# Selective-scan recurrences in groups of 32 channels by 4 states: input product made time-major, delta replicated by 32 SBUF transfers per unit

## The chip, the cores and the metric

The kernel is one program on 1 core of a Trainium2 chip. The metric is device time in microseconds (us) of one execution. The granted TensorE clock is given as a share of 2.4 GHz: 1.00 is 2.4 GHz and 0.50 is 1.2 GHz.

## The reference, cut to what matters

Eight sequences of 1024 steps by 128 channels go through a forward and a backward selective-scan block, a gated mixture of the two, a normalisation with residual, and then a mixture of eight experts. The block, for each direction (256 inner channels, 16 states, rank 64, 4 taps):

```python
xp = silu(causal_dw_conv(xp, conv_w, conv_b))
dbl = xp @ W_xproj
dt, Bm, Cm = dbl[..., :R], dbl[..., R:R + N], dbl[..., R + N:]
delta = softplus(dt @ W_dt + b_dt)
A = -exp(A_log)
dA = exp(delta[..., None] * A)
dBx = delta[..., None] * Bm[:, :, None, :] * xp[..., None]
h = dAt * h + dBxt            # for each step, 256 channels x 16 states
y = einsum('bdn,bn->bd', h, ct) + xp * Dp
y = y * silu(z)
```

## The kernel before, in words

The program has a recurrence phase (`mamba`) and an expert phase (`experts`, not touched). In the recurrence phase a row (one of 8 sequences) is cut into four **units**: a direction and 512 steps (forward first and second half, backward second and first half). A unit's 256 x 16 = 4096 recurrences are cut into 32 **groups** of 128 recurrences, one per partition. One group of one unit is a **slot**; 128 slots make a row, 1024 the phase. Slot s of VectorE is one `tensor_tensor_scan` over 512 steps (L946), and the other work is written around it by hand, at fixed slots, on each engine.

A group before is 8 channels by all 16 states. Four things are made for it:

- **delta**, replicated over the states: ScalarE and VectorE or GpSimd split delta into two parts (`dhi`, `dlo`: L681, L921, L464), SyncE stacks them with 8 transfers a unit (`stackD`, L357), and TensorE selects 128 rows from the stack with a one-pass product (L1161) into one of three PSUM buffers `D`. ScalarE takes exp(negA * delta) in place (L696).
- **u = delta * x** likewise: `uhi`, `ulo` (L686, L471), 8 transfers, a selection into `U` (L1171). VectorE multiplies it by B, which lies replicated in `Brep` (L931), into `dbx`.
- the **scan** of `D` and `dbx` into a ring of eight `hs` buffers (L946).
- the **output**: GpSimd multiplies two groups at once by the replicated C (L488, and in units 0 and 2 of a row it first copies the last column as carry, L484), and TensorE sums over states, four groups in four column tiles of 32 (L1183). VectorE then adds D * x (L956) and multiplies by silu(z) (L959).

The inputs of unit n + 1 are prepared beside the scans of unit n: the convolution as products with shifted weights (L1102), tanh for silu, the products for dt, B and C (L1122, L1132, L1141), softplus as Abs, Relu, Exp, Ln and a residue (L653 to L675, L449, L909, L914; a table load at L751 and one at L772), and z (L1116). Once a row come the layer norm, the gated sum and the turns (L1081, L990, L996). Prologue lines are L573, L878 and L1075; L1695 is of the expert phase.

Semaphores alone order the engines. What binds the ring of decays and of inputs is written as waits:

```python
pe.wait_ge(h_ready.sem, h_ready.at(b, before + 1))       # replicate_delta: D buffer free
dve.wait_ge(reduced.sem, reduced.at(b, (s - HRING) // 4 + 1))   # scan: hs buffer free
pool.wait_ge(h_ready.sem, h_ready.at(b, s + 2))          # two_groups: both scans done
```

Of the kernel before, what the change touches and what calls it, by code (L numbers as in the profile page):

```python
# [23 lines left out]
F32 = mybir.dt.float32  # L24
# [12 lines left out]
CPG = P // NS  # L37
GPH = P // CPG
GROUPS = NH * GPH
# [3 lines left out]
HRING, XRING, DRING = 8, 8, 3  # L43
# [32 lines left out]
def group_of(g):  # L76


    half, j = divmod(g, GPH)
    tile, r = j % 4, j // 4  # L80
    jj = 4 * tile + r
    return half, jj, jj % 8, 2 * half + jj // 8, tile, r

SHIFT = GROUPS + 9
DECAY_BUFFER = [(s + SLOTS) % DRING if s < SHIFT else s % DRING for s in range(SLOTS)]


def decay_buffer(s):

    own = DECAY_BUFFER[s]
    return own, max(e for e in range(s - 2 * DRING, s) if DECAY_BUFFER[e % SLOTS] == own)

AHEAD = [0] * 14 + [1, 2, 3, 4, 4, 3, 2, 1] + [0] * 10


def inputs_made(s):

    return range(s + 1 + AHEAD[(s - 1) % GROUPS], s + 2 + AHEAD[s % GROUPS])


# [20 lines left out]
STACK_DMAS = 4 * 16  # L127
LOADS = 21 * 16
PREP_DVE = 39

# [5 lines left out]
def mamba(nc, ctx, ident, cols, mhalf, x, ln_w, ln_b, W_in, b_in, conv_w, conv_b, W_xproj, W_dt,  # L136
# [10 lines left out]

    rows = sb("rows", [P, P])
    sel = sb("sel", [P, 8, P], F32R)
    red = sb("red", [P, 4, 32])  # L150
# [8 lines left out]
    Wdtx = sb("Wdtx", [P, 2, NH, RANK])  # L159
    Wbc = sb("Wbc", [P, 2, NH, 2, P])  # L160
# [4 lines left out]
    halfD = sb("halfD", [P, 4])  # L165
    halfbg = sb("halfbg", [P, 1])
# [30 lines left out]
    dbx = sb("dbx", [P, XRING, CH])  # L197
# [24 lines left out]
    made = {n: sig(n, 0) for n in ("ident_made", "masks_made", "cols_made", "bias_mm", "prep_dve",  # L222
                                   "rows_T", "zeros_made", "a_made", "half_made")}

# [5 lines left out]

    dstack_loaded = [sig(f"dstack{h}_loaded", UNITS * STACK_DMAS) for h in range(NH)]
    ustack_loaded = [sig(f"ustack{h}_loaded", UNITS * STACK_DMAS) for h in range(NH)]
# [15 lines left out]
    dt_mm = sig("dt_mm", UNITS)  # L248
    dt_ready = sig("dt_ready", UNITS)
    b_mm = sig("b_mm", UNITS)  # L250
    b_ready = sig("b_ready", UNITS)
    c_mm = sig("c_mm", UNITS)
    c_ready = sig("c_ready", UNITS)
# [10 lines left out]
    dhi_ready = sig("dhi_ready", UNITS * NH)  # L264
    dlo_ready = [sig(f"dlo{h}_ready", UNITS) for h in range(NH)]
    u_ready = sig("u_ready", UNITS * NH)
    uhi_ready = sig("uhi_ready", UNITS * NH)
    ulo_ready = sig("ulo_ready", UNITS * NH)
    drep_ready = sig("drep_ready", SLOTS)
    urep_ready = sig("urep_ready", SLOTS)  # L270
    da_ready = sig("da_ready", SLOTS)
    dbx_ready = sig("dbx_ready", SLOTS)
    h_ready = sig("h_ready", SLOTS)
    carry_saved = sig("carry_saved", GROUPS)
    hc_ready = sig("hc_ready", SLOTS // 2)
    reduced = sig("reduced", SLOTS // 4)
    yd_ready = sig("yd_ready", UNITS * NH)
# [23 lines left out]

    block = ctx.enter_context(nc.Block())
# [3 lines left out]
    def _(sp):  # L306
# [12 lines left out]
        load(rows[C_A:C_A + 2 * GROUPS, :], A_log.rearrange("d (g c) n -> (d g) (c n)", c=CPG))  # L319
# [20 lines left out]
        def stacks(b, u, half):  # L340


            sp.wait_ge(drep_ready.sem, drep_ready.at(b, GROUPS * (u - 1) + GPH * (half + 1)))
            sp.sem_inc(sp_ticks.sem, 1)
            sp.wait_ge(urep_ready.sem, urep_ready.at(b, GROUPS * (u - 1) + GPH * (half + 1)))
            sp.sem_inc(sp_ticks.sem, 1)
            k = NH * u + half + 1
            for hi, lo, hi_ready, lo_ready, made_lo, stack, signal in (
                    (dhi, dlo, dhi_ready, dlo_ready[half], u + 1, stackD, dstack_loaded[half]),
                    (uhi, ulo, uhi_ready, ulo_ready, k, stackU, ustack_loaded[half])):  # L350
                sp.wait_ge(hi_ready.sem, hi_ready.at(b, k))
                sp.sem_inc(sp_ticks.sem, 1)
                sp.wait_ge(lo_ready.sem, lo_ready.at(b, made_lo))
                sp.sem_inc(sp_ticks.sem, 1)
                for a in range(2):
                    for level, part in enumerate((hi, lo)):
                        sp.dma_start(stack[64 * level:64 * level + 64, 2 * half + a, :].bitcast(F32),  # L357
                                     part[64 * a:64 * a + 64, half, :].bitcast(F32)) \
                            .then_inc(signal.sem, 16)
# [4 lines left out]
        def store_x3(b):  # L364
            sp.wait_ge(x3_ready.sem, x3_ready.at(b, 1))
            sp.sem_inc(sp_ticks.sem, 1)
            sp.dma_start(dram_row(x3_rows, b), x3[:, :, :]).then_inc(x3_stored.sem, 16)
            sp.wait_ge(x3_stored.sem, x3_stored.at(b, 16))
            sp.sem_inc(sp_ticks.sem, 1)

        def row(b, next_row, last_end):
            for u in range(UNITS):
                stacks(b, u, 1)
                if u == 1 and next_row:
                    load_x(b + 1)
                if u == 2 and last_end:
                    load_residual(b - 1)
                if u < UNITS - 1:
                    stacks(b, u + 1, 0)
                elif next_row:  # L380
                    stacks(b + 1, 0, 0)
                if u == 3 and last_end:
                    store_x3(b - 1)

        stacks(0, 0, 0)
        row(0, True, False)
        with nc.sync.Fori(1, ROWS - 1) as b:
            row(b, True, True)
        row(ROWS - 1, False, True)
        load_residual(ROWS - 1)  # L390
        store_x3(ROWS - 1)

    @block.gpsimd
    def _(pool):
        nc.gpsimd.memset(ident[:, :], 0.0).then_inc(made["zeros_made"].sem, 1)
        nc.gpsimd.memset(sel_f, 0.0).then_inc(made["zeros_made"].sem, 1)
        nc.gpsimd.memset(red[:, :, :], 1.0).then_inc(made["zeros_made"].sem, 1)
# [3 lines left out]
        pool.wait_ge(made["zeros_made"].sem, 6)  # L401
# [3 lines left out]
        s4 = sel_f.rearrange("p k (d n) -> p k d n", n=NS)  # L405
        for i, base in enumerate((0, -64)):
            nc.gpsimd.affine_select(out=s4, in_=s4, compare_op=ALU.not_equal, fill=1.0, base=base,
                                    pattern=[[-CPG, 8], [-1, CPG], [0, NS]], channel_multiplier=1) \
                .then_inc(made["masks_made"].sem, 1)
            pool.wait_ge(made["masks_made"].sem, i + 1)  # L410
# [1643 lines left out]
```

## Time and profile before

| | |
|---|---|
| three runs | 2981.59, 2985.71, 2988.47 us, median 2985.71 |
| profiled execution | 2984.4 us, span 2982.6 us |
| busy over the span | DVE 2582.1 (87%), PE 2246.6 (75%), POOL 2010.7 (67%), ACT 1536.2 (52%) |
| granted TensorE clock, mean | 0.875 |

A span is the time from the first to the last instruction. Busy time is the time in which an engine executes at least one instruction; issuing a transfer or waiting is not busy. DVE is VectorE, ACT is ScalarE, POOL is GpSimd, PE is TensorE, SPq is the queue of SyncE, which issues transfers. A line number is that of the source above. A four-byte product of TensorE shows as two records, a transpose as one.

### The profile page before, as it was taken

What the parts mean: (1) busy time and instruction counts of PE and PEld (TensorE: products, weight loads), DVE (VectorE), ACT (ScalarE), POOL (GpSimd) and SP (SyncE); (2) the same over time, 40 slices, a digit from 0 to 9 for tenths busy, and PEclk for the clock granted to TensorE, in tenths of its full rate; (3) what the DMA queues carried; (4) which work ended last, traced back from release to release, by engine and by line L of the source; (5) the groups of instructions that cost most, each with busy time, mean ns of one, the idle gap of its engine ahead of it and who ended that gap; (6) DMA issues with size and microseconds to landing.
All of it is one profiled execution on the core that took longest, in us unless ns stands there. A gap on an engine that the chain in (4) does not pass through costs nothing. (4 is left out here: it accounts for less than half of the span.)

```text
span 2982.6 us, 35840 instructions
## 1 busy us (share of the span) xinstructions
PE 2246.6 (75%) x8313; PEld 1080.2 (36%) x8313; DVE 2582.1 (87%) x3968; ACT 1536.2 (52%) x2698; POOL 2010.7 (67%) x1538
## 2 busy tenths in 40 slices
PE   4878888788878787777788878878887732899940
PEld 2333333333333333333333323333332232799930
DVE  3999999999999999999999999999999664455753
ACT  4556555555555555555555655565555201456631
POOL 2867767767776676768676767676767337463776
PEclk9989898989998899899898989898988655899975
DMA  6111111111111111111111111111111045676842
GB/s 217 42 37 29 29 36 36 29 36 35 36 28 37 36 42 29 38 39 39 36 30 36 36 36 29 36 42 32 41 31 34 14 119 179 231 256 232 259 125 65
DMA packets 126367, 204.92 MB, mean 69 GB/s; under 512 B 18189, under 2 KB 60425, under 8 KB 125833
## 3 DMA queue, kind: packets, MB, share of 16 engines
q1 hardware_dynamic: 117704, 173.71, 20.7%
q0 software_dynamic: 8192, 16.79, 2.0%
q10 hardware_dynamic: 256, 12.06, 1.2%
q8 instruction: 74, 1.21, 0.2%
q14 instruction: 141, 1.15, 0.1%
HBM read 98.67 MB, written 48.78 MB: 49 GB/s over the span
## 5 line engine op out<-in xcount | busy, mean ns | idle before, releaser
L488 POOL TENSOR_TENSOR hs<-hs,Crep 128x1024 f32<-128x1024 f32 x512 | 1238.9, 2421 | 352.5 <-DVE hs L946 331.3
L696 ACT ACTIVATE D<-D,negA 128x512 f32<-128x512 f32 x1024 | 674.0, 660 | 768.0 <-PE D L1161 751.7
L1171 PE MATMUL U<-stackU,sel 128*128 128x512 f32 x1024 | 638.6, 628 | 138.8 <-DVE dbx L931 117.0
L1161 PE MATMUL D<-stackD,sel 128*128 128x512 f32 x1024 | 507.3, 495 | 301.4 <-DVE hs L946 298.7
L931 DVE TENSOR_TENSOR dbx<-U,Brep 128x512 f32<-128x512 f32 x1024 | 679.8, 671 | 36.4 <-PE U L1171 36.0
L946 DVE TENSOR_TENSOR_SCAN hs<-D,carry,dbx 128x512 f32<-128x512 f32 x512 | 650.0, 1273 | 18.5 <-PE Y L1183 18.2
L946 DVE TENSOR_TENSOR_SCAN hs<-D,dbx 128x512 f32<-128x512 f32 x512 | 618.5, 1211 | 5.1 <-PE Y L1183 4.4
L1171 PEld LDWEIGHTS U<-stackU,sel 128*128 128x128 f32 x1024 | 208.2, 203 | 698.5 <-DVE dbx L931 463.5
L1161 PEld LDWEIGHTS D<-stackD,sel 128*128 128x128 f32 x1024 | 210.7, 206 | 622.3 <-DVE hs L946 578.5
L1183 PE MATMUL Y<-hs,red 128*32 128x512 f32 x2048 | 312.2, 681 | 3.7 <-POOL hs L488 3.7
L1102 PE MATMUL W<-x2T,Wk 128*128 128x512 f32 x512 | 263.4, 619 | 5.0 <-DVE Wk L881 5.0
L2001 PEld LDWEIGHTS Ob<-wbuf,hT 128*128 128x128 f32 x1472 | 192.0, 191 | 17.7 <-issue 1.9
L2001 PE MATMUL Ob<-wbuf,hT 128*128 128x128 f32 x1472 | 193.6, 275 | 1.1 <-ACT hT L1679 1.1
L449 POOL TENSOR_TENSOR w1p<-ex,w1p 128x512 f32<-128x512 f32 x64 | 81.6, 1275 | 157.4 <-ACT w1p L668 153.8
L484 POOL COPY carry<-hs 128x2 f32<-128x2 f32 x256 | 63.6, 248 | 173.1 <-DVE hs L946 173.0
L1991 PE MATMUL Hb<-xhi,w1s 128*128 128x512 f32 x368 | 160.8, 438 | 0.0
L1581 POOL DMA_INDIRECT xg_scratch<-xln,slot x128 | 128.5, 1004 | 43.4 <-issue 36.0
L1607 POOL DMA_INDIRECT ya<-yg_scratch,slot x128 | 128.7, 1006 | 36.9 <-issue 36.9
L1860 DVE TENSOR_TENSOR Ob<-Ob,wbuf 128x512 f32<-128x512 f32 x46 | 32.1, 699 | 109.3 <-PE Ob L2001 109.3
L1102 PEld LDWEIGHTS W<-x2T,Wk 128*128 128x128 f32 x512 | 102.1, 201 | 56.1 <-issue 37.1
L681 ACT ACTIVATE dhi<-lg 128x512 fp32r<-128x512 f32 x64 | 40.3, 630 | 152.8 <-DVE lg L914 152.7
L1679 ACT ACTIVATE hT<-Hb,wbuf 128x512 f32<-128x512 f32 x184 | 116.1, 683 | 0.0
(202 smaller groups left out, 3194.1 us busy)
## 6 DMA issues: line engine op xcount, KB each, us to landing
w1s<-w1tab_scratch SPq DMA_DIRECT2D x46, 512.0 KB, 3.8
wbuf<-wtab_scratch SPq DMA_DIRECT2D x46, 450.0 KB, 4.5
stackD<-dhi SPq DMA_DIRECT2D x128, 128.0 KB, 2.3
stackD<-dlo SPq DMA_DIRECT2D x128, 128.0 KB, 2.4
stackU<-uhi SPq DMA_DIRECT2D x128, 128.0 KB, 2.3
stackU<-ulo SPq DMA_DIRECT2D x128, 128.0 KB, 2.4
xtile<-xg_scratch SPq DMA_DIRECT2D x46, 256.0 KB, 2.8
yg_scratch<-ytile SPq DMA_DIRECT2D x46, 256.0 KB, 2.4
```

The source lines that it names most:

```text
L488: nc.gpsimd.tensor_tensor(h, h, Crep[:, u % 2:u % 2 + 1, :].to_broadcast([P, 2, CH]), ALU.mult) \
L696: nc.scalar.activation(D[:, k, :], D[:, k, :], ACT.Exp, scale=negA[:, at:at + 1]) \
L931: nc.vector.tensor_tensor(dbx[:, s % XRING, :], U[:, s % 2, :], Brep[:, u % 2, :], ALU.mult) \
L946: nc.vector.tensor_tensor_scan(directed(hs[:, s % HRING, :], d), directed(D[:, decay_buffer(s)[0], :], d), directed(dbx[:, s % XRING, :], ...
L1102: product = nc.tensor.matmul(W[:, half, :], Wk[:, d, k, P * half:P * half + P], x2T[:, at:at + CH], start=(k == 0), stop=(k == TAPS - 1))
L1161: nc.tensor.matmul(D[:, to, :], sel[:, k, :], stackD[:, q, :], start=True, stop=True) \
L1171: nc.tensor.matmul(U[:, s % 2, :], sel[:, k, :], stackU[:, q, :], start=True, stop=True) \
L1183: last = nc.tensor.matmul(Y[32 * tile:32 * tile + 32, :], red[:, r, :], hs[:, s % HRING, :], start=(r == 0), stop=(r == 3))
L1581: nc.gpsimd.indirect_dma_start(out=xg[b], out_offset=bass.IndirectOffsetOnAxis(slot[:, b, k, t:t + 1], 0), in_=xln[:, b, t, :], in_offset= ...
L1607: nc.gpsimd.indirect_dma_start(out=ya[:, c % NF, k, j, :], out_offset=None, in_=yg[b], in_offset=bass.IndirectOffsetOnAxis(slot[:, b, k, t ...
L1991: last = nc.tensor.matmul(Hb[:, n % HB, :], w, xx[:, g % 2, :], start=(m == 0), stop=(m == 2))
L2001: last = nc.tensor.matmul(Ob[:, q, j, :], hT[:, n % HB, P * j:P * j + P], wbuf[:, k, E_W2 + DM * f:E_W2 + DM * f + DM], start=(f == 0 and ...
```

## The change

A group is now 32 channels by 4 states. Groups run in four rounds of eight (`ROUNDS`, `RSLOTS`): a round has four states and all 256 channels.

- **delta**: the 32 channels of a group are 32 rows of `lg`, and they are copied four times with transfers within SBUF, 16 for each half of the channels, 32 a unit, 64 KB each (`spread_delta`). `Drep` has 8 buffers for the 8 groups of a round, and every round reads them anew. `decay` writes exp into one of four SBUF buffers `da`.
- **u * B**: u is turned to time-major by TensorE (`turn_u`) and taken to `uT` by ScalarE. There B is a scalar per partition (`BT`), and each product covers 256 channels of 128 steps and one state. Of the 64 products a unit, ScalarE makes 48 and VectorE 16 (`times_b`, `TD` = 1), into the double buffer `uB`. Four transposes per slot bring a group back into a PSUM buffer `bb`, one of four (`turn_back`). The VectorE product per slot (`scan_input`) is gone, and so are the splits, the stacks and the selections.
- **C**: goes through DRAM (`store_c`) and comes back with four broadcasts a round (`spread_c`).
- **D * x**: a product on TensorE (`skip`) that starts the sum in `Y`, which now has a buffer for each half; gating is one VectorE operation.
- dt, B and C come from one product (`product_dbl`), and the preparation of a unit is spread over 40 slots, by one clock (`step`) on each engine.
- The decay rates are laid out by 16 small products at the start; the row's work is the same, at other slots.

The core of the diff:

```diff
-HRING, XRING, DRING = 8, 8, 3
+HRING = 8
...
+DEEP = 4
+ROUNDS = NS // 4
+RSLOTS = GROUPS // ROUNDS
+FIRST, LAST = -72, 124
+TD = 1
+DSPREAD = 16 * 16
...
-        def stacks(b, u, half):
...
+        def spread_c(b, u, r):
+            if r == 0:
+                sp.wait_ge(c_stored.sem, c_stored.at(b, 16 * (u + 1)))
+                sp.sem_inc(sp_ticks.sem, 1)
+            sp.wait_ge(hc_ready.sem, hc_ready.at(b, (GROUPS * (u - 1) + RSLOTS * (r + 1)) // 2))
             sp.sem_inc(sp_ticks.sem, 1)
...
+            for n in range(4):
+                at = 4 * r + n
+                sp.dma_start(Crep[32 * n:32 * n + 32, r, :], cR[u % 2, at:at + 1, :].to_broadcast([32, CH])) \
+                    .then_inc(crep_loaded[r].sem, 16)
+
+        def spread_delta(b, u, half):
+            sp.wait_ge(delta_ready.sem, delta_ready.at(b, NH * u + half + 1))
+            sp.sem_inc(sp_ticks.sem, 1)
+            sp.wait_ge(da_ready.sem, da_ready.at(b, GROUPS * u - 4 + 4 * half))
+            sp.sem_inc(sp_ticks.sem, 1)
+            for q in range(4):
+                for n in range(4):
+                    sp.dma_start(Drep[32 * n:32 * n + 32, 4 * half + q, :], lg[32 * q:32 * q + 32, half, :]) \
+                        .then_inc(drep_loaded[half].sem, 16)
...
+        def step(b, s, before, after):
+            unit, whole, slot = clock(b, s, before, after)
+            for half in range(NH):
+                if at := unit(-6 + 4 * half):
+                    spread_delta(*at, half)
+            if at := unit(-28):
+                store_c(*at)
+            for r in range(ROUNDS):
+                if at := unit(-22 + RSLOTS * r):
+                    spread_c(*at, r)
...
+                if at := unit(-21 + half):
+                    softplus_residue(*at, half)
+                if at := unit(-18 + 2 * half):
+                    make_u(*at, half)
...
+        def times_b(b, u, r, k):
+
+            t, n = divmod(k, 4 - TD)
...
+            nc.scalar.activation(uB[:, r % 2, t, :, 32 * n:32 * n + 32],
+                                 uT[:, u % 2, t, :].rearrange("p (g c) -> p g c", c=32), ACT.Copy,
+                                 scale=BT[:, u % 2, t, 4 * r + n:4 * r + n + 1]).then_inc(uba_ready.sem, 1)
...
-            act.wait_ge(drep_ready.sem, drep_ready.at(b, s + 1))
-            nc.scalar.activation(D[:, k, :], D[:, k, :], ACT.Exp, scale=negA[:, at:at + 1]) \
...
+            if g in (0, 4):
+                act.wait_ge(drep_loaded[g // 4].sem, drep_loaded[g // 4].at(b, DSPREAD * (u + 1)))
+            act.wait_ge(h_ready.sem, h_ready.at(b, s - DEEP + 1))
+            nc.scalar.activation(da[:, s % DEEP, :], Drep[:, k, :], ACT.Exp, scale=negA[:, at:at + 1]) \
                 .then_inc(da_ready.sem, 1)
...
+            if at := slot(-2):
+                decay(*at)
+            for r in range(ROUNDS):
+                for i in range(6):
+                    if at := unit(RSLOTS * r - 9 + i):
+                        per = 4 * (4 - TD)
+                        for k in range(per * i // 6, per * (i + 1) // 6):
+                            times_b(*at, r, k)
...
-            nc.vector.tensor_tensor(dbx[:, s % XRING, :], U[:, s % 2, :], Brep[:, u % 2, :], ALU.mult) \
-                .then_inc(dbx_ready.sem, 1)
+        def times_b(b, u, r, k):
+
+            t, n = divmod(k, TD)
+            n += 4 - TD
...
+            nc.vector.tensor_scalar(uB[:, r % 2, t, :, 32 * n:32 * n + 32],
+                                    uT[:, u % 2, t, :].rearrange("p (g c) -> p g c", c=32),
+                                    BT[:, u % 2, t, 4 * r + n:4 * r + n + 1], None, ALU.mult).then_inc(ubd_ready.sem, 1)
...
-            nc.vector.scalar_tensor_tensor(Y[:, :], xp2[:, u % 2, half, :], halfD[:, 2 * d + half:2 * d + half + 1],
-                                           Y[:, :], ALU.mult, ALU.add).then_inc(yd_ready.sem, 1)
...
+            if 0 <= s < SLOTS:
+                scan(b, s)
+            for r in range(ROUNDS):
+                for i in range(4):
+                    if at := unit(RSLOTS * r - 8 + i):
+                        for k in range(TD * i, TD * (i + 1)):
+                            times_b(*at, r, k)
...
+        def turn_back(b, s):
+
+            u, g = divmod(s, GROUPS)
+            r, k = divmod(g, RSLOTS)
+            if k == 0:
+                pe.wait_ge(uba_ready.sem, uba_ready.at(b, 4 * (4 - TD) * (ROUNDS * u + r + 1)))
+                pe.wait_ge(ubd_ready.sem, ubd_ready.at(b, 4 * TD * (ROUNDS * u + r + 1)))
+            pe.wait_ge(h_ready.sem, h_ready.at(b, s - DEEP + 1))
+            for t in range(4):
+                last = nc.tensor.transpose(bb[:, s % DEEP, P * t:P * t + P], uB[:, r % 2, t, k, :], ident[:, :])
+            last.then_inc(b_made.sem, 1)
```

## Rows read from the trace of the kernel before

**Rows 1.** The scans: least/median/largest ns, first and last start us.

```profile
L946 DVE TENSOR_TENSOR_SCAN hs<-D,dbx x512: 1196/1211/1225, 71.1 to 2285.7; 128x512 f32<-128x512 f32 x171
L946 DVE TENSOR_TENSOR_SCAN hs<-D,carry,dbx x512: 1256/1273/1284, 135.1 to 2355.7; 128x512 f32<-128x512 f32 x171
```

**Rows 2.** Busy time of each engine in a stretch of the phase.

```profile
core 0: us, PE busy (x) PEld busy (x) DVE busy (x) ACT busy (x) POOL busy (x), PEclk, DMA share, GB/s
1000.00:1600.00 600.00, 480.67 (x1517) 189.70 (x1515) 580.10 (x725) 335.08 (x510) 423.27 (x282) 0.91 0.15 36
```

**Rows 3.** VectorE groups: count, busy us, mean ns, idle before, releaser.

```profile
L931 DVE TENSOR_TENSOR dbx<-U,Brep 128x512 f32<-128x512 f32 x1024 | 679.8, 671 | 36.4 <-PE U L1171 36.0
...
L914 DVE TENSOR_TENSOR lg<-lg,w1p 128x512 f32<-128x512 f32 x64 | 104.5, 1633 | 0.0
L909 DVE TENSOR_TENSOR lg<-lg,rl 128x1024 f32<-128x1024 f32 x32 | 68.8, 2149 | 11.2 <-ACT lg L675 11.2
```

**Rows 4.** Timeline of VectorE and POOL: start us, duration us, operation, count.

```profile
1032.46 5.65 POOL L488 TENSOR_TENSOR hs<-hs,Crep 128x1024 f32<-128x1024 f32 x2
1032.93 2.97 DVE L909 TENSOR_TENSOR lg<-lg,rl 128x1024 f32<-128x1024 f32 x1
...
1159.13 2.36 POOL L488 TENSOR_TENSOR hs<-hs,Crep 128x1024 f32<-128x1024 f32 x1 [2.29 <-DVE hs L946]
...
1160.75 1.09 DVE L990 TENSOR_SCALAR tok<-tok,mvG,rsG 128x128 f32<-128x128 f32 x2
```

**Rows 5.** Two TENSOR_SCALAR groups of VectorE, columns as in the first.

```profile
L990 DVE TENSOR_SCALAR tok<-tok,mvG,rsG x64: 311/336/840, 579.9 to 2392.5; 128x128 f32<-128x128 f32 x64
...
L878 DVE TENSOR_SCALAR Wz<-hs,cols x2: 353/354/355, 25.3 to 28.8; 128x256 f32<-128x256 f32 x2
```

**Rows 6.** Groups of POOL, columns as for VectorE.

```profile
L488 POOL TENSOR_TENSOR hs<-hs,Crep 128x1024 f32<-128x1024 f32 x512 | 1238.9, 2421 | 352.5 <-DVE hs L946 331.3
...
L484 POOL COPY carry<-hs 128x2 f32<-128x2 f32 x256 | 63.6, 248 | 173.1 <-DVE hs L946 173.0
```

**Rows 7.** Groups of ACT, columns as for VectorE.

```profile
L696 ACT ACTIVATE D<-D,negA 128x512 f32<-128x512 f32 x1024 | 674.0, 660 | 768.0 <-PE D L1161 751.7
...
L751 ACT ACT_TABLE_LOAD x31 | 39.8, 1283 | 0.6
...
L664 ACT ACTIVATE w1p<-ex,ones 128x1024 f32<-128x1024 f32 x32 | 36.5, 1139 | 0.0
...
L1695 ACT ACTIVATE ya<-ya,gw 128x128 f32<-128x128 f32 x64 | 20.4, 391 | 95.1 <-DMA ya<-yg_scratch,slot 95.0
```

**Rows 8.** Timeline of ACT: four scaled copies in a row.

```profile
2755.85 1.28 ACT L1695 ACTIVATE ya<-ya,gw 128x128 f32<-128x128 f32 x4
```

**Rows 9.** Timeline of PE: transposes and long products at either clock.

```profile
25.38 1.94 PE L1081 MATMUL W<-ident,tok 128*128 128x128 f32 x8 [5.72 <-ACT tok L601]
...
553.59 1.09 PE L1081 MATMUL W<-ident,a 128*128 128x128 f32 x8
...
1009.85 1.97 PE L1122 MATMUL W<-xp,Wdtx 128*64 128x512 f32 x2
...
1033.65 1.02 PE L1141 MATMUL W<-xp,Wbc 128*128 128x512 f32 x2
```

**Rows 10.** Busy time in a stretch of the expert phase.

```profile
2410.00:2430.00 20.00, 15.88 (x74) 15.01 (x73) 16.20 (x132) 4.18 (x7) 5.71 (x9) 0.50 0.50 148
```

**Rows 11.** The reduction on PE, columns as for VectorE.

```profile
L1183 PE MATMUL Y<-hs,red 128*32 128x512 f32 x2048 | 312.2, 681 | 3.7 <-POOL hs L488 3.7
```

**Rows 12.** Timeline of SyncE's queue: two issues behind others.

```profile
1043.63 0.59 SPq L357 DMA_DIRECT2D stackD<-dlo  x1
1044.27 0.59 SPq L357 DMA_DIRECT2D stackD<-dhi  x1
```

**Rows 13.** Transfers: KB each, median us from issue to landing.

```profile
stackD<-dhi SPq DMA_DIRECT2D x128, 128.0 KB, 2.3
```

**Rows 14.** Timeline of the prologue: small products on PE.

```profile
16.09 3.58 PE L1075 MATMUL W<-cols,hs 128*128 128x1 f32 x16 [0.36 <-ACT cols L553]
```

More of the change, by code:

```diff
@@ L300, in dram_row, with clock, unit, whole @@
         return view[b] if isinstance(b, int) else view[bass.ds(b, 1), :, :, :].rearrange("o p t d -> (o p) t d")
+    def clock(b, s, before, after):
+        def unit(rel):
+            u, r = divmod(s - rel, GROUPS)
+            if r or u < -UNITS or u >= 2 * UNITS:
+                return None
+            if u < 0:
+                return (b - 1, u + UNITS) if before else None
+            if u >= UNITS:
+                return (b + 1, u - UNITS) if after else None
+            return b, u
+        def whole(rel):
+            k, r = divmod(s - rel, SLOTS)
+            if r or (k < 0 and not before) or (k > 0 and not after) or abs(k) > 1:
+                return None
+            return b if k == 0 else b + 1 if k > 0 else b - 1
+        def slot(rel):
+            n = s - rel
+            if n < 0 or (n >= SLOTS and not after):
+                return None
+            return (b, n) if n < SLOTS else (b + 1, n - SLOTS)
+        return unit, whole, slot
     block = ctx.enter_context(nc.Block())
@@ L536, in _, with step @@
-        rstds_in(0)
-        for half in range(NH):
-            softplus_residue(0, 0, half)
-        make_u(0, 0, 0)
-        low_u(0, 0, 0)
-        row(0, True, False)
-        with nc.gpsimd.Fori(1, ROWS - 1) as b:
-            row(b, True, True)
-        row(ROWS - 1, False, True)
-        for c in range(NCH):
-            sum_directions(ROWS - 1, c)
-        rstds_gated(ROWS - 1)
+        def step(b, s, before, after):
+            unit, whole, slot = clock(b, s, before, after)
+            for half in range(NH):
+                if at := unit(-21 + half):
+                    softplus_residue(*at, half)
+                if at := unit(-18 + 2 * half):
+                    make_u(*at, half)
+            for c in range(NCH):
+                if (row := whole(147 + GROUPS * c)) is not None:
+                    sum_directions(row, c)
+            if (row := whole(-71)) is not None:
+                rstds_in(row)
+            if (row := whole(223)) is not None:
+                rstds_gated(row)
+            if 0 <= s < SLOTS and s % 2 == 1:
+                two_groups(b, s - 1)
@@ L550, in _ @@
+        for s in range(FIRST, SLOTS):
+            step(0, s, False, True)
+        with nc.gpsimd.Fori(1, ROWS - 1) as b:
+            for s in range(SLOTS):
+                step(b, s, True, True)
+        for s in range(SLOTS + LAST):
+            step(ROWS - 1, s, True, False)
     @block.scalar
@@ L821, in _ @@
+        for s in range(FIRST, -40):
+            step(0, s, False, True)
+        act.wait_ge(made["prep_dve"].sem, PREP_DVE)
+        for s in range(-40, SLOTS):
+            step(0, s, False, True)
+        with nc.scalar.Fori(1, ROWS - 1) as b:
+            for s in range(SLOTS):
+                step(b, s, True, True)
+        for s in range(SLOTS + LAST):
+            step(ROWS - 1, s, True, False)
         act.wait_ge(padded.sem, 2 * BATCHES * 16)
@@ L827, in _, with done @@
         count = [0]
-        def step(instruction):
+        def done(instruction):
             instruction.then_inc(prep, 1)
@@ L1067, in _ @@
+        for s in range(FIRST, SLOTS):
+            step(0, s, False, True)
+        with nc.vector.Fori(1, ROWS - 1) as b:
+            for s in range(SLOTS):
+                step(b, s, True, True)
+        for s in range(SLOTS + LAST):
+            step(ROWS - 1, s, True, False)
     @block.tensor
```

859 lines of the change are left out of this document (328 added, 531 removed).

## The prediction

> **What bounds the kernel now.** The scans come first: the two forms of the scan say where the recurrence phase lies. It begins at 71.1 us and its last scan starts at 2355.7 [rows 1]; 1024 scans make 32 units (a direction, 512 steps, 32 groups each), so a unit takes 71.4 us. The row's closing work at its end and the expert phase behind it (from some 2400 to 2982.6) are not touched by the change.
>
> Next, the busy times of a stretch in the middle [rows 2]: in 600 us VectorE (DVE) is busy 580.1, PE 480.7, GpSimd (POOL) 423.3, ScalarE (ACT) 335.1. For a unit that is 69.0, 57.2, 50.4 and 39.9 us. VectorE is the bound, with 2.4 us idle a unit; what any other engine does is hidden as long as it is not late. Its groups [rows 3] show two things. The product that makes the scan's input costs as much as half the scan, once per slot (a slot is one group of one unit): 0.671 us in the record, about 0.60 from start to start. And two-input operations on SBUF alone run far above their cost: `lg<-lg,w1p` 1633 ns on the mean.
>
> **Where VectorE and POOL exclude each other.** This decides the sum, so it is read in single rows [rows 4]. At 1159.13 POOL starts a product that takes 2.36 us, so until 1161.49. At 1160.75 VectorE asks for two TENSOR_SCALAR of 128 elements; the pair takes 1.09 us, against some 0.6 for a pair at the median of 336 ns [rows 5]. The first of them ends only after POOL. At 1032.93 the 1024-element sum takes 2.97 us, against 1.23 where POOL is idle, and ends 1.1 us after the POOL product that began at 1032.46; POOL's two products, 2.36 each, take 5.65 together. So whichever comes second waits for the whole rest of the other. The scan and the product from PSUM do not do this: their spread is 1196 to 1225 ns [rows 1].
>
> From the median alone (L990: 311 least, 336 median, 840 most [rows 5]) one would charge next to no waiting per TENSOR_SCALAR. The Trainium skill (SBUF — State Buffer, Who interferes with whom) says that a VectorE instruction in a two-port mode and a GpSimd instruction take one port pair in turn, each for its whole length, which speaks against this change. By the median the sum below would come to some 60 us a unit, by that rule to the 67.6 that I take from the single rows.
>
> **The change part by part, per unit, VectorE.** It loses 32 products at 0.60, 19.2 us [rows 3]; the first of the two steps of each gating, two operations of that size with a PSUM operand, 1.3 us; and one subtraction of 512 elements, 0.6. From 69.0 that leaves 47.9. It gains 16 products of u with B (256 elements, both sides SBUF, a scalar per partition). The nearest row is L878, the same operation on 256 elements in the quiet prologue, 354 ns [rows 5]; 0.33 from start to start, 5.3 us. That makes 53.2.
>
> Then their waits. They stand one behind each scan in slots 0 to 3, 8 to 11, 16 to 19 and 24 to 27. POOL starts its 2.36 us product [rows 4, 6] when the odd scan of a pair ends. The TENSOR_SCALAR behind that odd scan is ahead of it and costs its 0.33; it pushes POOL's end to about 2.66 behind the odd scan. The next scan ends at 0.30 + 1.19 = 1.49, and its TENSOR_SCALAR waits 1.17; in the half of the units where POOL first copies the carry (248 ns [rows 6]) 1.4. Eight such waits at 1.3 are 10.4. Bounds: nothing (if POOL has always finished, or the mode is another) and 16 times 2.4, 38 (each meets a fresh POOL product). I take 10.4, by the order of the rows. VectorE: 63.6 busy, with today's 2.4 idle 66.0.
>
> **ACT.** 39.9 today. The decays move from PSUM to an SBUF source and stay at about 0.60 each. It loses four splits and three evacuations and gains the one of the joint product, a small one for B and two for u: 2 us less. It gains 48 products with B, 256 elements with a pointer scale. Between 391 ns at 128 and 660 at 512 elements that is 0.48 [rows 7], and four in a row take 1.28 us where each lasts 391, so 0.09 overlaps [rows 8]: 0.39 each, 18.7. Sum 57, below VectorE's 66, though not everywhere: slots 7 to 12 hold six decays (3.6), twelve products (4.7), two table loads at 1.28, four passes of 1024 elements at up to 1.14 and four of 512 at 0.57 [rows 7], 17.7 in all against 13 of VectorE's, which ACT's lead of three decays (da has four buffers) covers.
>
> **POOL.** It loses three subtractions of 512 elements and stays under its 50.
>
> **PE.** Two 512-column selections per slot go; four 128-column transposes come. Eight of such take 1.09 us at full clock [rows 9], so four 0.62: 20 us. With the reductions (312.2 us for 256 of four slots [rows 11], 1.22 each, 9.8), 18 products of 512 columns at 1.02 for two records [rows 9] (18.4) and 5 of small things it is 53. Hidden under 66, but it serves a ring of four and is not always at full clock, see the rivals; I put 0.6 for that.
>
> **DMA.** Delta is spread by 16 transfers of 64 KB for each half, into buffers that the last round of the unit before still reads. Half 0 may go once decay 27 is done, about 0.7 behind the start of scan 24, and must be there for decay 32, 13.8 us after that start (eight scans, four products, two waits, silu). Issues now stand 0.64 apart, for 64 partitions [rows 12], and take 2.3 us to land [rows 13]. No row has 32 partitions; bounds are 0.32 (half) and 0.64, I take 0.55, nearer the row of the same kind. Then half 0 is in at 0.7 + 8.8 + 2.3 = 11.8: in time. Half 1 queues behind it and behind four transfers of C: 0.7 + 8.8 + 2.2 + 8.8 + 2.3 + 0.6 for the decay = 23.4 against 22.3 at which scan 36 would start. 1.1 late; with 0.32 nothing, with 0.64 4.3. SP's queue holds nothing else that matters then. I take 1.0.
>
> **Start and end.** Ahead of the first scan come 16 small products on PE for the decay rates (8 small ones take 3.6 us today [rows 14], so 7), and the first unit waits for half 1 behind the other transfers, some 4. The end loses one gating step. +11 in all, bounds 0 and 20.
>
> **Sum.** 66.0 + 1.0 + 0.6 = 67.6 a unit, 3.8 less than 71.4; 32 units give 122. The profiled execution took 2984.4 (span 2982.6), the median of the three runs is 2985.7, the same within 0.05%. 2984.4 - 122 + 11 = 2873.
>
> **Rivals.**
> A. The products with B do not wait (another mode, or POOL done by then). For it: the median of L990 is hardly above its least. Against it: the single rows. Then VectorE needs 53 and ACT 57, and ACT's dense slots 7 to 12 cannot be covered by its lead; with three slots of lead, some 3 us, 60 a unit: 2984.4 + 11 - 365 = 2630.
> B. PE's clock. In 2410 to 2430 us PE is busy 15.9 of 20 us, with the transposes and small products of the routing, and the granted clock stays at 0.50, 1.2 GHz [rows 10]; in the recurrence phase it is 0.91 on the mean [rows 2]. The change turns 64 long selections into 128 transposes. At 1.2 GHz eight transposes take 1.94 and a pair of records 1.97 instead of 1.02 [rows 9], so PE's 53 become some 94. PE is the bound as soon as about half of its work runs at 1.2 GHz (53 + 0.45 x 41 = 71.4), and scans then wait for PE's write of the input. At 0.55 a unit takes 75.5: 3126; with 73.5, 3063. This is the case on the other side.
> C. The spreading binds. With 0.64 per issue the unit is 66.0 + 4.3 + 0.6 = 70.9 and the time 2979: no change. Were landing 2 us slower as well, 3040.
> D. VectorE waits more than reckoned, because POOL falls behind in slots 10 to 19 (two residues and two products of u lie there): 2 us a unit, inside my own range.
>
> **Numbers.** Forecast (65.5 to 70 a unit, 2805 to 2950): 0.43. A and what lies between it and the forecast: 0.22. B: 0.20. C: 0.12, about a third each of faster, same, slower. Slower for small reasons of start and waits: 0.03. The likeliest is 2873. The range 2700 to 3080 leaves out the best of A (0.1) and the worst of B and C (0.08). About 0.2%, 6 us, is what a measurement of this kernel tells from no change. Faster 0.68, same 0.05, slower 0.27.
>
> **What would show it.** Right: TENSOR_SCALAR on VectorE 512 times with a median near 0.35 and a mean near 1.0 us, POOL's product of pairs at 2.4 to 2.6; scans idle for PE and ACT under 4 us a unit; first decay of half 1 a little late for a DMA; first scan near 82. Wrong: a mean of TENSOR_SCALAR below 0.5 (A), a granted clock below 0.75 in the phase with scans waiting for PE (B), decays waiting more than 2 us per unit for the transfers (C).

## The result and the profile after

The changed kernel takes 3009.68 us (median of 6 runs, 3001.32 to 3019.07) against 2986.06 (6 runs, 2981.59 to 2989.19): a ratio of 1.0081, interval 1.0057 to 1.0106. It is slower by 0.8%, where 3.8% faster was forecast. Its profiled execution has a span of 3005.2, against 2982.6 before.

The scans again, their waits with them:

```profile
L878 DVE TENSOR_TENSOR_SCAN hs<-da,bb x512: 1178/1207/1223, 76.5 to 2326.4; 128x512 f32<-128x512 f32 x171
L878 DVE TENSOR_TENSOR_SCAN hs<-da,carry,bb x512: 1239/1268/1284, 148.7 to 2383.6; 128x512 f32<-128x512 f32 x171
its engine sat idle before it (us, times) until:
  PE Y L1090: 210.5, 56
  ACT da L659: 123.9, 43
  PE bb L1073: 78.2, 34
  issue: 18.0, 15
```

From 76.5 to 2383.6 are 32 units of 72.1 us, against 71.4 [rows 1]. That is +22.5 us; the start 5.4 later and what follows the last scan 5.3 shorter (621.6 against 626.9) leave the +22.6 of the two spans. So the whole result lies in the length of a unit. The scans' engine is idle ahead of them for 431 us by these rows, 13.5 a unit, where the forecast had 4.0 (2.4 as before, 1.0 for the transfers, 0.6 for PE), mostly in three waits: a scan result's buffer that PE's reduction (Y) has not freed, 6.6 a unit; a decay that is late, 3.9; the scan's input (bb) that PE has not written, 2.4. ("issue" is idle time for which the profile shows no releaser, 0.6.)

The same stretch as in [rows 2]:

```profile
1000.00:1600.00 600.00, 466.90 (x2172) 239.39 (x2172) 486.87 (x572) 479.65 (x897) 402.54 (x268) 0.84 0.20 50
```

PE, its weight loads, VectorE, ScalarE, POOL, then the granted clock. Per unit: VectorE 58.5 us (69.0 before), ScalarE 57.6 (39.9), PE 56.1 (57.2), POOL 48.4 (50.4), the clock 0.84 (0.91). VectorE did lose its work: its busy time fell by 10.5, where 5.4 was forecast, and it became idle instead of fast. Run 1 below shows that about half of the idle time (7.0 of the 13.5) comes with the first wait of this row of the decays:

```profile
L659 ACT ACTIVATE da<-Drep,negA x1024: 703/712/732, 75.7 to 2380.2; 128x512 f32<-128x512 f32 x171
its engine sat idle before it (us, times) until:
  DMA Drep<-lg: 316.6, 60
```

Sixty waits, about two a unit, 9.9 us a unit: ScalarE waits for the replicated delta. Single rows of one unit's border (the timeline; start, duration, engine; in brackets the idle time ahead and its releaser):

```profile
1001.83 1.04 PE L1073 MATMUL bb<-ident,uB 128*128 128x128 f32 x8
...
1014.41 1.21 DVE L878 TENSOR_TENSOR_SCAN hs<-da,bb 128x512 f32<-128x512 f32 x1
...
1015.46 10.06 SPq L357 DMA_DIRECT2D Drep<-lg  x16
...
1025.72 1.82 SPq L347 DMA_DIRECT2D Crep<-c_scratch  x4
...
1026.31 1.21 DVE L878 TENSOR_TENSOR_SCAN hs<-da,bb 128x512 f32<-128x512 f32 x1
1027.07 0.72 ACT L659 ACTIVATE da<-Drep,negA 128x512 f32<-128x512 f32 x1 [2.85 <-DMA Drep<-lg]
...
1027.86 10.02 SPq L357 DMA_DIRECT2D Drep<-lg  x16
...
1028.62 1.28 DVE L878 TENSOR_TENSOR_SCAN hs<-da,carry,bb 128x512 f32<-128x512 f32 x1
...
1039.41 0.72 ACT L659 ACTIVATE da<-Drep,negA 128x512 f32<-128x512 f32 x1 [6.33 <-DMA Drep<-lg]
...
1040.32 2.59 DVE L878 TENSOR_TENSOR_SCAN hs<-da,carry,bb 128x512 f32<-128x512 f32 x2 [4.36 <-ACT da L659]
...
1042.25 0.57 ACT L592 ACTIVATE dbl<-W 96x512 f32<-96x512 f32 x1
...
1042.87 1.89 PE L1044 MATMUL W<-ident,dbl 96*128 96x16 f32 x8 [4.12 <-ACT dbl L592]
...
1044.69 2.07 PE L1054 MATMUL W<-dbl,Wdt 64*128 64x512 f32 x2
...
1046.69 1.97 PE L1073 MATMUL bb<-ident,uB 128*128 128x128 f32 x8
...
1047.85 1.28 DVE L878 TENSOR_TENSOR_SCAN hs<-da,carry,bb 128x512 f32<-128x512 f32 x1 [3.05 <-PE bb L1073]
...
1053.35 1.78 PE L1090 MATMUL Y<-hs,red 128*32 128x512 f32 x8
...
1055.21 1.28 DVE L878 TENSOR_TENSOR_SCAN hs<-da,carry,bb 128x512 f32<-128x512 f32 x1 [6.08 <-PE Y L1090]
```

Sixteen issues take 10.06 us, 0.63 each. The last of them ends at 1025.52, and the decay that needs them starts at 1027.07. Half 1 gets to the queue 2.3 after 1025.52, behind the four of C, and its first decay starts at 1039.41: ScalarE stood 6.33 us, the scan 4.36. Then it goes on. The copy of `dbl` is in ScalarE's queue behind that decay, PE stands 4.12 for it, then works at half the clock (eight transposes 1.97, against 1.04 at 1001.83). A scan waits 3.05 for PE's output `bb`, and PE's reduction, in the same queue, frees the scans' buffers so late that a scan waits another 6.08. The two kinds of wait that look like PE's fault are, in this unit, the third link of the same chain.

### The profile page after: what moved, and what is told of

It is laid out like the page before. It is cut to its first block and busy times, and to the rows that moved or that the text cites. A ratio compares the mean times of both kernels' runs of the same rounds, so it can differ in the third digit from the quotient of the medians.

```text
span 3005.2 us, 41733 instructions
## 1 busy us (share of the span) xinstructions
PE 2185.0 (73%) x10777; PEld 1273.0 (42%) x10777; DVE 2204.2 (73%) x3360; ACT 2071.8 (69%) x4136; POOL 1893.2 (63%) x1436
## 5 line engine op out<-in xcount | busy, mean ns | idle before, releaser
L659 ACT ACTIVATE da<-Drep,negA 128x512 f32<-128x512 f32 x1024 | 730.7, 714 | 418.8 <-DMA Drep<-lg 316.6
L1073 PEld LDWEIGHTS bb<-ident,uB 128*128 128x128 f32 x4096 | 545.6, 160 | 739.5 <-issue 445.1
L1073 PE MATMUL bb<-ident,uB 128*128 128x128 f32 x4096 | 732.0, 314 | 122.7 <-DVE hs L878 96.0
L878 DVE TENSOR_TENSOR_SCAN hs<-da,bb 128x512 f32<-128x512 f32 x512 | 611.7, 1207 | 240.0 <-PE Y L1090 116.0
L878 DVE TENSOR_TENSOR_SCAN hs<-da,carry,bb 128x512 f32<-128x512 f32 x512 | 642.4, 1268 | 193.4 <-PE Y L1090 94.6
L646 ACT ACTIVATE uB<-uT,BT 128x256 f32<-128x256 f32 x1536 | 687.4, 497 | 0.0
L862 DVE TENSOR_SCALAR uB<-uT,BT 128x256 f32<-128x256 f32 x512 | 340.5, 665 | 3.1 <-ACT uT L636 3.1
L1090 PE MATMUL Y<-hs,red 128*32 128x512 f32 x2048 | 328.4, 700 | 12.1 <-POOL hs L462 11.8
L1030 PE MATMUL W<-x2T,Wz 128*128 128x512 f32 x128 | 89.3, 789 | 95.5 <-ACT fbT L667 95.5
L1036 PE MATMUL W<-xp,Wdbc 128*96 128x512 f32 x128 | 86.7, 766 | 98.8 <-DVE xp L834 98.8
L1061 PE MATMUL W<-ident,u 128*128 128x128 f32 x256 | 49.0, 323 | 105.6 <-DVE sz L840 57.9
L1054 PE MATMUL W<-dbl,Wdt 64*128 64x512 f32 x128 | 122.4, 1056 | 0.0
```

Of the source, the lines that this page charges most:

```text
L646: nc.scalar.activation(uB[:, r % 2, t, :, 32 * n:32 * n + 32], uT[:, u % 2, t, :].rearrange("p (g c) -> p g c", c=32), ACT.Copy, scale=BT[ ...
L659: nc.scalar.activation(da[:, s % DEEP, :], Drep[:, k, :], ACT.Exp, scale=negA[:, at:at + 1]) \
L862: nc.vector.tensor_scalar(uB[:, r % 2, t, :, 32 * n:32 * n + 32], uT[:, u % 2, t, :].rearrange("p (g c) -> p g c", c=32), BT[:, u % 2, t, ...
L878: nc.vector.tensor_tensor_scan(directed(hs[:, s % HRING, :], d), directed(da[:, s % DEEP, :], d), directed(bb[:, s % DEEP, :], d), initial ...
L1073: last = nc.tensor.transpose(bb[:, s % DEEP, P * t:P * t + P], uB[:, r % 2, t, k, :], ident[:, :])
L1090: last = nc.tensor.matmul(Y[32 * q:32 * q + 32, half, :], red[:, :], hs[:, s % HRING, :], start=False, stop=(r == ROUNDS - 1), skip_group_ ...
```

## The experiments

Theory T: the time went to the late transfers of delta, and they are late because their start is tied to the decays of the unit before. Rivals: Q, PE's queue and ScalarE's dense slots make the idle whatever the transfers do; L, the waits of VectorE and POOL for each other took it. "A unit" is from the first scan's start to the last one's, over 32, each from its own profile. Given are the median time of a version and its ratio to the kernel before, with the 95% interval. The diffs are against the changed kernel and cut to what matters, "..." marks what is left out.

**1. Two sets of delta tiles.**

```diff
-    u2 = sb("u2", [P, NH, CH])
-    Drep = sb("Drep", [P, 8, CH])
+    u2 = w1p
+    Drep = sb("Drep", [P, 2, 8, CH])
...
-            sp.wait_ge(da_ready.sem, da_ready.at(b, GROUPS * u - 4 + 4 * half))
+            sp.wait_ge(da_ready.sem, da_ready.at(b, GROUPS * (u - 1) - 4 + 4 * half))
```

> The replicated delta gets a second set of eight tiles (the product of u is put over a tensor that is free by then, to find the room), so that the transfers no longer wait for the decays of the unit before; their number, their bytes and their order in SP's queue stay. Theory T (transfers late): with the changed kernel a unit takes 72.1 us, VectorE busy 58.5 of it, 13.6 idle; ScalarE waits 9.9 us a unit for these transfers, and the idle of the scans for PE behind it follows from that wait. Then the wait for transfers goes to under 0.5 a unit, the scans' idle to 2 to 5 us, a unit to 61 to 64, the time to 2650 to 2750. Rival Q (order and clock of PE and ScalarE): the idle is made by PE's queue in the first ten slots, whose heavy ScalarE work is there anyway; then the wait for transfers goes but the scans wait elsewhere, and the time falls by less than 100 us, to over 2910.

Measured: 2787.46 us, ratio 0.9336 (0.9319 to 0.9353). A unit 65.2.

```profile
L878 DVE TENSOR_TENSOR_SCAN hs<-da,bb x512: 1175/1207/1223, 74.3 to 2107.5; 128x512 f32<-128x512 f32 x171
L878 DVE TENSOR_TENSOR_SCAN hs<-da,carry,bb x512: 1241/1267/1281, 144.3 to 2161.0; 128x512 f32<-128x512 f32 x171
its engine sat idle before it (us, times) until:
  PE Y L1090: 145.2, 84
  issue: 54.2, 53
  PE bb L1073: 5.4, 8
  ACT da L659: 4.7, 7
```

and of the decays' waits (316.6 us in the changed kernel):

```profile
  DMA Drep<-lg: 7.5, 3
```

The same 32 transfers with the same bytes are now waited for 0.2 us a unit. A unit is 6.9 shorter, 221 for 32, and the time fell by 222. Q falls, T stands. It came out 37 us above T's range, since the scans still idle 6.5 a unit, 4.5 of it for the reductions: only about a third of that wait was due to the transfers.

**2. By DRAM, one store and 4 reads of 256 KB per half.** Buffers as in the changed kernel.

```diff
+            sp.dma_start(dR[half], lg[:, half, :]).then_inc(d_stored[half].sem, 16)
...
-            for q in range(4):
-                for n in range(4):
-                    sp.dma_start(Drep[32 * n:32 * n + 32, 4 * half + q, :], lg[32 * q:32 * q + 32, half, :]) \
-                        .then_inc(drep_loaded[half].sem, 16)
+            for n in range(4):
+                sp.dma_start(Drep[32 * n:32 * n + 32, 4 * half:4 * half + 4, :],
+                             dR[half].rearrange("(q c) t -> c q t", c=32)).then_inc(drep_loaded[half].sem, 16)
```

> Buffers as in the changed kernel. Each half of delta is stored to DRAM once as soon as it is made, and read back by 4 transfers of 256 KB in place of 16 of 64 KB; the wait for the decays stands before these 4. Theory T with issue cost (16 issues at 0.63 us are 10.1 us of the 12 that a half takes): 4 issues take 2.5 us, landing 3 to 5, so half 0 is there 6 to 8 us after decay 27, against 8.8 needed; wait for transfers under 2 us a unit, time within 40 us of the kernel with two sets of tiles, 2660 to 2790. If the bytes cost and not the issues (1 MB written per half; a transfer of 512 KB of x lands in 4.3 us, so some 9): half 0 in after 11, wait 5 or more a unit, time above 2900. Rival Q: above 2910 in any case.

Measured: 2793.29, ratio 0.9348 (0.9329 to 0.9367), a unit 65.5, ScalarE's wait for delta 0.4 us in all. That is 6 us above run 1, as T had it, and 3 above the end of its range in us. From the list of DMA issues (KB each, median us to landing), and the queue at one unit:

```profile
Drep<-d_scratch SPq DMA_DIRECT2D x256, 256.0 KB, 4.8
```

```profile
1047.64 1.74 SPq L363 DMA_DIRECT2D Drep<-d_scratch  x4
```

Four issues in 1.74 us and 4.8 to land, 6.5 together, against 11.6 for sixteen. A landing more than twice as long is cheap next to twelve issues saved. So the issues, not the bytes, made a half late. As this kernel keeps the old tensor for u, it also shows that run 1 does not owe its gain to the new place of u.

**3 and 4. VectorE's share of the products with B: none, and two of four** (`TD = 0`, `TD = 2`), transfers late as in the changed kernel.

> All 64 products of u with B per unit on ScalarE, none on VectorE (16 of them now: mean 665 ns, 10.6 us a unit, of which 5.4 are above the 0.33 of one without POOL). Buffers and transfers as in the changed kernel. Theory T: VectorE (58.5 busy of 72.1) is not what bounds; it falls to 48, ScalarE rises from 57.6 to 64, a unit stays or grows by up to 3: 3000 to 3110. Rival L (the waits of VectorE and POOL for each other are what the time went into): a unit falls by 5 to 10, 2690 to 2850.

> 32 of the 64 products per unit on VectorE, 32 on ScalarE. Each at 0.665 as now: VectorE 58.5 + 10.6 = 69.1, ScalarE 57.6 - 6.2 = 51.4. Theory T: ScalarE catches up a little faster behind the late transfers, VectorE has less idle to give: a unit 71 to 75, 2975 to 3105. Rival L: each added product costs its full 0.665 of path, a unit 82, 3330.

Measured: 3068.52, ratio 1.0267 (1.0245 to 1.0289), a unit 74.2; and 3076.97, ratio 1.0293 (1.0251 to 1.0336), a unit 74.3. Both lie in T's ranges. Without products VectorE is busy 398.41 of 600 us, 49.3 a unit, and the kernel is slower:

```profile
1000.00:1600.00 600.00, 451.56 (x2079) 233.07 (x2078) 398.41 (x422) 505.29 (x983) 379.43 (x252) 0.83 0.19 49
```

(run 3, columns as above.) L falls for the changed kernel: there neither engine's sum is the bound.

**5 and 6. Sixteen buffers for the scans' results** (`HRING = 16`), in the changed kernel and in the one by DRAM. To find the room, u is put over `w1p`, as in run 1.

> Changed kernel with 16 buffers for the scans' results instead of 8 (transfers still late). The changed kernel's scans wait 6.6 us a unit for PE's reductions to free a buffer, 3.9 for decays, 2.4 for PE's write of the input. Theory T+R (a part of the loss behind the late transfers is the ring of results): the 6.6 goes, a unit falls by 3 to 6, 2820 to 2915. Rival F (what is late is PE's queue as a whole, the reductions and the writes of the scan's input alike, the ring is only where it is booked): the wait moves to the input, a unit falls by less than 1.5, 2960 to 3010.

> By DRAM with 4 transfers per half, and 16 buffers for the scans' results. Theory R: of the 7 us that the scans still idle per unit, 4.5 go: 61 a unit, 2650 to 2700. Rival F: the wait moves to PE's write of the input, 64 to 65 a unit, 2760 to 2795.

Measured: 2990.07, ratio 1.0023 (1.0010 to 1.0035), a unit 71.5; and 2763.49, ratio 0.9256 (0.9234 to 0.9278), a unit 64.7. The first one's scans:

```profile
  PE bb L1073: 164.9, 78
  ACT da L659: 118.1, 41
  issue: 83.8, 58
```

The wait for reductions is gone, the one for PE's other output has doubled, from 78.2 to 164.9, and the idle time without a releaser has grown from 18.0 to 83.8. The time, 20 us less, is in the range of rival F: PE's queue as a whole is late, and one waits at whichever of its products one needs first. The second gave 30 us over run 2, inside F's range as well, though only 1.0 us a unit of the wait moved to PE's other output there. The scans' idle fell from 6.8 to 3.3 a unit, but VectorE's busy time rose from 57.7 in run 2 to 59.4, 1.6 of it in the products with B (mean 796 ns, against 695): less idle, more waiting for POOL inside instructions.

**7. POOL's product of a pair cut to 8 columns**, two sets of tiles. Leaves out the product with C for the other 504 columns.

> Two sets of delta tiles as in the first experiment, and POOL's product of a pair of groups with C is left out but for 8 of 512 columns, so its 2.4 us becomes some 0.2. Prices the waits between VectorE and POOL: VectorE's products with B go from a mean of 0.665 to 0.33 (5.4 us a unit less) and the other SBUF operations of VectorE by some 2 to 3 more. If VectorE's path is what is left: a unit from 65.2 to 56 to 59, 2490 to 2590. If ScalarE (57 busy) and PE's queue bound it: 60 to 64, 2620 to 2750.

Measured: 2607.93, ratio 0.8731 (0.8709 to 0.8753), a unit 59.9.

```profile
L862 DVE TENSOR_SCALAR uB<-uT,BT 128x256 f32<-128x256 f32 x160 | 53.8, 336 | 0.0
L851 DVE TENSOR_TENSOR lg<-lg,w1p 128x512 f32<-128x512 f32 x20 | 16.1, 803 | 0.0
```

(groups of instructions, 1000 to 1600 us: busy, mean ns.) In run 1 the means over the whole trace are 700 and 1787 ns. VectorE's busy time goes from 57.9 to 50.4 a unit: 7.5 us of waits for POOL, of which the unit gets 5.3 back. The time lies between the two ranges expected; ScalarE, busy 56.3 of 59.9, is now the busiest engine.

**8. Two sets of tiles, no product on VectorE** (`TD = 0`).

> Two sets of delta tiles, and all 64 products of u with B on ScalarE. VectorE 57.9 - 10.6 = 47.3 busy, ScalarE 56.7 + 6.2 = 63. If the 65.2 us of a unit are VectorE's (waits for POOL among them): a fall, limited by ScalarE, to 63 to 64, 2725 to 2750. If ScalarE's dense slots bound it already: 68 to 72 a unit, 2870 to 3000.

Measured: 2732.18, ratio 0.9153 (0.9131 to 0.9175), a unit 63.5, ScalarE busy 590.21 of 600 us, 62.5 a unit.

```profile
1000.00:1600.00 600.00, 467.20 (x2405) 247.18 (x2405) 465.33 (x503) 590.21 (x1148) 444.31 (x294) 0.90 0.22 56
```

The edit that made the changed kernel 59 us slower makes this one 55 faster. With the transfers out of the way VectorE, its waits among it, is on the path, and L is right after all, in the other kernel.

**9. Tile by tile**: the same eight tiles, each overwritten after its own last decay.

```diff
-            sp.wait_ge(da_ready.sem, da_ready.at(b, GROUPS * u - 4 + 4 * half))
...
             for q in range(4):
+                sp.wait_ge(da_ready.sem, da_ready.at(b, GROUPS * u - 7 + 4 * half + q))
...
-                if at := unit(-6 + 4 * half):
+                if at := unit(-9 + 3 * half):
```

> The same buffers and the same 32 transfers, but each tile of delta is overwritten as soon as its own last decay (24 to 31) is done, not a half at a time, and both halves go ahead of the four transfers of C. Theory T (start times, not bandwidth or the number of transfers as such): the transfers start 3 decays, some 6 us, earlier; 32 issues at 0.63 take 20.2, landing 1.5, so all is there 21.7 after decay 24, where decay 36 is due after 12 slots of 2.05, 24.6. Wait for transfers under 0.5 us a unit, 2770 to 2810, as with two sets of tiles. Against it (the transfers disturb whatever their start): above 2900.

Measured: 2819.78, ratio 0.9447 (0.9424 to 0.9470), a unit 66.2, ScalarE waiting 2.1 a unit for delta. No memory and no transfer is saved. Half 0 has three decays of head start, and half 1 goes ahead of C's four transfers: 190 us of the 222. It missed its range by 10 us, as the wait was not under 0.5.

**10. A second set for half 0 alone**, u over `w1p` again.

> Only the first half of delta gets a second set of tiles; the second half still waits for decay 31. Its 16 issues and landing take 11.6 us from there, and decay 36 is due 5 slots of 2.05 later, 10.3. Theory T: 1 to 3 us late per unit, a unit 65.2 + 1 to 3, 2820 to 2885. If each us of wait on ScalarE costs a full us of unit, the number follows the wait that the profile shows; if less, ScalarE's lead and VectorE's own waits take some of it up.

Measured: 2827.56, ratio 0.9473 (0.9450 to 0.9496), a unit 66.4, ScalarE's wait 120.7 us in 31 times, 3.8 a unit. Time and unit are in T's range. With runs 1, 9 and the changed kernel this is a scale. Waits of 0.2, 2.1, 3.8 and 9.9 a unit give units of 65.2, 66.2, 66.4 and 72.1: the first 3.8 us cost 1.2, the next 6.1 cost 5.7. My reading is that ScalarE's lead of three decays takes up the first few us of lateness and little of the rest. It is not shown by itself: the changed kernel waits about twice a unit (60 times) and run 10 once (31 times), and the versions differ in more than the length of the wait.

**11. VectorE's products in pairs behind odd scans**, two sets of tiles (`for i in (1, 3)`, two products each, for one product at each of `i` = 0 to 3).

> Two sets of delta tiles; VectorE's 16 products with B stand in pairs behind the second and fourth scan of each round, where POOL's product of the pair is only just released, in place of one behind each of four scans. Theory L (the wait is for the rest of a POOL product that runs, so it depends on the place): mean of these products falls from about 0.68 to 0.35 to 0.45, a unit by 3 to 5, 2640 to 2700 if VectorE's path binds, at least 2760 if ScalarE's does. Rival (the two take turns wherever they stand, or POOL, pushed back, then meets other operations of VectorE): mean above 0.55, time within 15 us of 2787.

Measured: 2842.45, ratio 0.9518 (0.9498 to 0.9538), a unit 66.8, slower than run 1 by 55 us, where neither theory had it. The mean of a product is 833 ns, not 350 to 450. The timeline shows why:

```profile
1100.88 2.71 DVE L862 TENSOR_SCALAR uB<-uT,BT 128x256 f32<-128x256 f32 x2
1101.04 2.40 POOL L462 TENSOR_TENSOR hs<-hs,Crep 128x1024 f32<-128x1024 f32 x1 [1.61 <-DVE hs L878]
```

POOL starts while the first product runs and gets in between the two; the second ends at 1103.59, when POOL has ended at 1103.44. Of the 18 pairs between 1100 and 1240 us nine take 2.45 to 2.74, one 1.76, and eight 0.58 to 0.70. My expectation moved two products to a place that is free for one. The Trainium skill (SBUF — State Buffer, Who interferes with whom) has the port pair shared by the two engines as an exclusive lock; the pair of rows agrees, 2.71 us for two instructions of 0.33.

**12. By DRAM, 16 buffers, nothing on VectorE**, u over `w1p`.

> The version that the runs point to: delta by DRAM in 4 transfers per half, 16 buffers for results, all 64 products with B on ScalarE. ScalarE has 62.5 us of work a unit and was 98% busy with two sets of tiles (63.5 a unit, 2732). Expected 62.8 to 63.5, 2705 to 2732; the ring can't bring more, as ScalarE binds.

Measured: 2736.88, ratio 0.9161 (0.9136 to 0.9186), a unit 63.7: 5 us above what was expected and no gain over run 8; ScalarE is busy 587.62 of 600 us.

**13. Each product alone behind an odd scan**, two sets of tiles:

```diff
-                    if at := unit(RSLOTS * r - 8 + i):
+                    if at := unit(RSLOTS * r - 9 + 2 * i):
```

> Two sets of delta tiles; each of VectorE's 16 products with B stands alone behind an odd scan (the second of a pair), none behind an even one. In the run with pairs there the second of two took 2.4 us: POOL's product starts as the first ends, and the second waits for all of it. Theory L2 (VectorE's next SBUF operation waits for the rest of POOL's product; one that stands alone ahead of it does not): mean of these products 0.35 to 0.50 against 0.70, a unit from 65.2 to 61 to 64, 2650 to 2750. Rival (POOL, which runs behind by a product for much of a unit, meets the odd ones as well): mean above 0.60, time within 20 us of 2787.

Measured: 2691.60, ratio 0.9020 (0.8998 to 0.9042), a unit 62.3. Nothing but the places differs from run 1, and 96 us are gone.

```profile
L862 DVE TENSOR_SCALAR uB<-uT,BT 128x256 f32<-128x256 f32 x512 | 259.3, 507 | 3.1 <-ACT uT L636 3.1
```

The time is in the range expected, and the mean of 507 ns just above its own (350 to 500). It is 193 less than in run 1. A unit is 3.0 us shorter, and 16 times 0.193 is 3.1.

**14. Eight of the 64 products on VectorE**, alone behind odd scans, 56 on ScalarE, two sets of tiles.

> Two sets of delta tiles; 8 of the 64 products with B on VectorE, alone behind odd scans, 56 on ScalarE. ScalarE 62.5 - 3.1 = 59.4 a unit, VectorE 49.2 + 8 times 0.35 to 0.7, 52 to 55. Where ScalarE bound the version with none on VectorE (63.5 a unit, 2732) this gives 60.5 to 62.5, 2640 to 2705. If it stays within 15 us of 2732, ScalarE's sum was not the bound, its dense slots and PE's queue behind them are.

Measured: 2676.07, ratio 0.8966 (0.8945 to 0.8987), a unit 61.5, ScalarE busy 575.21 of 600. This is the fastest version that does the whole work: 11.1% under the changed kernel, 10.3% under the one before. ScalarE's sum was the bound of run 8, since 3.5 us less of it (59.0) gave 2.0 a unit.

## Why the prediction was wrong

**The step that failed** is "I take 1.0" for the transfers; they cost 6.9 a unit (run 1). Three things are in it.

- The price of an issue. I took 0.55, between 0.32 and the 0.64 of the nearest row [rows 12]. It is 0.63: half the partitions saved nothing. An issue with half the partitions looks like half the work, and that guess stood where a row was. My own sum at 0.64 had half 1 4.3 us late; the scan's wait in the unit above is 4.36, an agreement of one unit.
- When half 0 is due. "In time: 11.8 against 13.8" counted to the scan and left out the decay's own 0.7; in the unit above the data were in 12.7 after the start of scan 24, where the scan without them would have started at 13.1.
- What stands behind the waiting instruction. I added the lateness to the unit as if only the scan waited. ScalarE's queue and PE behind it cost more, part of it perhaps by PE's clock. Between run 1 and the changed kernel the scans' wait for decays grew by 3.7 a unit, that for PE's two products by 4.3; idle with no releaser is 1.1 less in the changed kernel.

So rival C was the one, and worse than its number: 70.9 a unit and 2979 at 0.64, without what stands behind the wait. The prediction named the sign to look for (decays waiting over 2 us a unit); 9.9 were found.

**The sum.** Per unit, the transfers cost 5.9 more than the 1.0, and all the rest is 1.4 less (66.6 forecast, 65.2 in run 1): 4.5 more, 144 us. Start and end were to cost 11 and cost 0.1 (5.4 and -5.3). Together that is the way from 2873 to the 3006.9 of the profiled execution.

**The waits of VectorE and POOL**, the largest doubtful term: 10.4 charged, and 16 times (0.665 - 0.33) = 5.4 measured, by this group of the changed kernel:

```profile
L862 DVE TENSOR_SCALAR uB<-uT,BT 128x256 f32<-128x256 f32 x512 | 340.5, 665 | 3.1 <-ACT uT L636 3.1
```

The mechanism held (rows of run 11, and run 13 by place alone), the count did not: I let every product behind an even scan meet POOL's for 1.3. The single rows show fewer: of three at 1056.41, 1057.84 and 1059.27 the last alone waits (0.33, 0.33, 1.28). VectorE: 63.6 forecast, less the 5.0 that were not waited, 58.6, and 58.5 measured, so the removed work, 19.2 + 1.3 + 0.6, and the added 5.3 fit together, if VectorE's other waits for POOL stayed as they were. In the kernel without late transfers the mean is 700 ns and not 1.0 us either.

**The idle** of 2.4 carried over from before was too low by 5: run 1 keeps 57.9 busy in 65.2. Against the waits that were charged too high it nearly cancels, 66.0 + 0.6 forecast without transfers and 65.2 found. That this part came out near is luck.

**ScalarE** 57 forecast, 57.6 measured. **POOL** under 50, 48.4. **PE** 53, 56.1, and 50.9 in run 1, where the clock was higher (0.89, against 0.84) (the 0.62 put for four transposes came out, 0.60 to 0.66 at full clock). **The start**: first scan forecast near 82, found at 76.5.

**Rival A** (no lock waits) had its test below 0.5 us; the mean was 0.665, so it is not that. **Rival B** (PE's clock) is half of a case: the clock fell to 0.84, not below 0.75, and the half-speed stretch that holds the work from 1044 to 1055 follows PE's wait of 4.12; with the transfers off the path it is 0.89 in the same stretch (run 1) and 0.93 in runs 13 and 14. Single rows give the order: PE stands from 1038.75 to 1042.87, and the granted clock is 1.00 until 1041 and 0.50 from 1042 on, so here the wait began first. The clock also falls at 1034, after PE stood 2.52, and at 1065, after it stood 2.21; for these two no chain from a transfer was followed. What share of the 6.9 it carries was not tried by itself, and stays open.

## What to carry to other kernels

Where many small transfers fill a buffer that still has readers, write the chain out: last reader, issues times the spacing of the nearest row, landing, the consumer's own time, and ask what is queued behind the consumer; here 3.8 us of waiting a unit cost 1.2, and 9.9 cost 6.9. The cure is an earlier start (a second buffer, or release by tile) or fewer issues, and either alone gave most of it here (190 to 222 us). Then measure the other levers again: moving VectorE's products to ScalarE was worth +59 us in front of that wait and -55 behind it.

## What the runs showed of the hardware

Of a DMA from one part of SBUF to another, 64 KB over 32 partitions, the queue takes 0.63 us, as it took 0.64 for one over 64 partitions [rows 12]; four of 256 KB from DRAM took 1.74, 0.43 each. Two instructions of VectorE of 0.33 us that stand one behind the other let POOL in between in about half of the pairs of run 11: 2.71 us for the two, against 0.59 where it did not. And where VectorE has an instruction for SBUF decides its price by more than its size: 700 ns behind each scan, 833 in pairs, 507 alone behind odd scans, 336 with POOL's work cut, each the mean of all.
